# The last pair, the router and the stores of a one-core transformer block rearranged

**Profiler page.** How to read it: one execution, slowest core, us unless ns; L and a number is a source line. 1 busy time by engine, 2 the same in 40 slices (tenths; PEclk the granted TensorE clock), 3 DMA queues, 4 the chain that set the end, 5 groups by cost and what they waited for, 6 DMA issues and landing times.

```text
span 239.2 us, 6882 instructions
## 1 busy us (share of the span) xinstructions
PE 209.0 (87%) x2660; PEld 152.0 (64%) x2660; DVE 159.0 (66%) x352; ACT 122.9 (51%) x261; POOL 95.5 (40%) x232
## 2 busy tenths in 40 slices
PE   2988898989899899899899997987879999999870
PEld 2665676767677687587587675776757765555430
DVE  6483667379589788968968968577742654566550
ACT  0227427575576747846848658647672522233220
POOL 6573155345715816735654572172250002111200
PEclk9999999999999999999999999999979999999996
DMA  6982020036100010010010010010010110112221
GB/s 200 366 292 88 4 88 4 4 121 233 30 16 3 13 37 3 7 41 3 0 43 10 3 33 14 3 31 20 0 34 14 48 27 0 47 64 73 72 67 60
DMA packets 10381, 13.23 MB, mean 55 GB/s; under 512 B 1902, under 2 KB 8558, under 8 KB 10222
## 3 DMA queue, kind: packets, MB, share of 16 engines
q1 hardware_dynamic: 9086, 11.36, 14.7%
q10 hardware_dynamic: 1264, 1.44, 1.9%
HBM read 8.28 MB, written 2.26 MB: 44 GB/s over the span
## 4 chain that ended last, share of the span: by engine, by line
PE 54%; DVE 20%; ACT 12%; issue 8%; DMA 1%; DVEq 1%; ACTq 0%
PE ps L616 10%; PE ps L899 7%; ACT prob L488 5%; PE ps L693 5%; PE ps L759 5%; PE ps L886 5%; DVE mx L997 5%; DVE dif L1005 4%; PE ps L643 3%; PE ps L730 3%; PE ps L791 3%; PE ps L686 2%; PE ps L647 2%; PE ps L711 2%; DMA wt<-in_wtok 1%
## 5 line engine op out<-in xcount | busy, mean ns | idle before, releaser
L373 POOL TENSOR_TENSOR dif<-dif,rc 128x512 f32<-128x512 f32 x32 | 32.9, 1049 | 55.0 <-DVE rc L1031 55.0
L488 ACT COPY prob<-ps 64x512 f32<-64x512 f32 x64 | 37.5, 586 | 29.1 <-PE ps L730 27.9
L997 DVE TENSOR_REDUCE mx<-ps 128x16 f32<-128x1024 f32 x16 | 19.6, 1225 | 23.0 <-PE ps L693 23.0
L616 PE MATMUL ps<-wt,xin 128*128 128x256 f32 x108 | 28.3, 416 | 5.5 <-DMA wt<-in_wtok 4.5
L616 PEld LDWEIGHTS ps<-wt,xin 128*128 128x128 f32 x108 | 21.4, 205 | 10.0 <-DMA wt<-in_wtok 4.5
L411 POOL COPY wsel<-wall 128x129 f32 x16 | 6.3, 393 | 43.9 <-DVE gate L1176 19.8
L598 ACT ACTIVATE hid<-ps,wsel 64x69 f32<-64x69 f32 x32 | 9.9, 314 | 25.8 <-PE ps L886 25.8
L1029 DVE TENSOR_REDUCE total<-dif 128x16 f32<-128x1024 f32 x16 | 19.5, 1217 | 5.2 <-ACT dif L514 5.2
L514 ACT ACTIVATE dif<-dif 128x1024 f32<-128x1024 f32 x16 | 16.9, 1057 | 11.5 <-DVE dif L1005 11.5
L730 PE MATMUL ps<-ident,dif 128*128 128x128 f32 x128 | 20.3, 281 | 2.5 <-issue 2.5
L791 PE MATMUL ps<-wt,ident 128*128 128x256 f32 x86 | 22.1, 399 | 0.0
(11 more groups left out here) (171 smaller groups left out, 384.4 us busy)
## 6 DMA issues: line engine op xcount, KB each, us to landing
xin<-in_patches SPq DMA_DIRECT2D x8, 384.0 KB, 5.5
out_rows<-res SPq DMA_DIRECT2D x8, 276.0 KB
res<-h SPq DMA_DIRECT2D x64, 32.0 KB
wall<-in_experts SPq DMA_DIRECT2D x1, 1540.0 KB, 9.0
h<-in_txt SPq DMA_DIRECT2D x7, 128.0 KB, 4.4
wt<-in_wtok ACTq DMA_DIRECT2D x3, 256.0 KB, 3.6
xin<-in_patches SPq DMA_DIRECT2D x3, 128.0 KB, 3.9
posb<-in_pos_rows SPq DMA_DIRECT2D x1, 256.0 KB, 5.4
```

Of the source, the lines that this page charges most:

```text
L373: pool.tensor_tensor(at, at, by.unsqueeze(3).to_broadcast([P, HQ, 2, QM]), ALU.mult).then_inc(norm_done, 1)
L488: act.copy(prob[0:QM, b % PS, f * HH:(f + 1) * HH, 0:QM], ps[f * QM:(f + 1) * QM, xp_bank(i, s), :].rearrange("p (h q) -> p h q", q=QM))\
L616: last = nc.tensor.matmul(ps[:, bank, 0:C], xin[:, n % XS, k, :], wt[:, k, :], start=(k == 0), stop=(k == KX - 1))
L997: nc.vector.tensor_reduce(mx[:, :].rearrange("p (r c) -> p r c", r=HQ), ps[:, 0:HQ, 0:4 * QM].rearrange("p r (c k) -> p r c k", k=QM), AX_ ...
```

**Starting point.**

| what | value |
|---|---|
| time, median of 3 runs | 239.84 us (239.74 to 240.19) |
| the profiled execution: its own time / its span | 240.92 us / 239.2 us |
| busy: PE, PEld, DVE, ACT, POOL | 209.0, 152.0, 159.0, 122.9, 95.5 us |
| granted TensorE clock, mean | 0.984 |
| POOL L373, normalise half a pair (128x512), mean of one | 1049 ns |
| ACT L488, copy half of a sequence's probabilities (64x512), mean of one | 586 ns |
| DVE L1029, sums of a pair (128x1024), mean of one | 1217 ns |
| DMA of the stores, out_rows<-res | 8 issues of 276.0 KB |

**Reference program.**

```python
def reference(x, txt, ...):
    h = tok(x)                                     # 36 patches per image @ W + b, class token, position: (32, 37, 256)
    h = concatenate([h, txt], axis=1)              # B=32 sequences of T=69 tokens, C=256
    h = h + attn(layernorm(h))                     # latent q, k, v; 16 heads of 16; causal softmax; projection
    h = h + moe(layernorm(h))
    return h

def moe(x):                                        # 8 experts, hidden size 64, one expert for a whole sequence
    z = layernorm(x) * ln_g + ln_b
    z_bn = (mean(z, axis=1) - bn_mean) * rsqrt(bn_var + EPS) * bn_g + bn_b
    probs = softmax(z_bn @ Wr + br)                # one row of 8 for each sequence
    idx = argmax(probs); gate = probs[idx]
    h = relu(z @ W_down[idx] + b_down[idx])
    return (h @ W_up[idx] + b_up[idx]) * gate
```

**Patch.**

- In the loop, ScalarE copies the first half of the probabilities of `(i - 1, 1)` ahead of the exponentials when i is odd; in the last iterations the transposes of the left rows go ahead of the fills, and there are fewer fills.
- The last pair: VectorE normalises its first sequence and GpSimd its second; they are transposed into banks 4 and 0; ScalarE copies the first out and VectorE the second; their weighted values go to banks 2 and 3, and each engine copies its own on.
- The last four row tiles are projected into four banks and pass singly through residual, statistics and aggregation; the square roots are taken in two halves, and ScalarE standardises two of the tiles.
- The router's sums of the last two groups and of the rest and class rows come from matmuls of the standardised rows with 0/1 selection columns; their scale and shift are folded into `zr_scale`, `main_shift` and `raw_shift`. The transposes and scaled copies of those two groups (`transpose_z`, `z_out`) come after it.
- The expert's index is taken from the logits, and the gate is the reciprocal of the sum of exponentials; index and gate are broadcast separately, and VectorE loads one register before its first copy.
- A store is cut by tokens (64 and 5), and the last four sequences are stored as 2, 1 and 1. `h1_last` also releases the last moves into `res` tile by tile.

```diff
...
+    if i == NPAIR - 1 and s == 1:
+        return 0
     return 7 if i % 2 == 0 and s == 1 else 4
 LT, CLS = 2, 3
+PROJ = (1, 7, 5, 0)
+z7 = xh[:, 0, :, :]
+zz = xh[:, 1, :, :]
...
     for g in range(NG):
-        sp.wait_ge(h1_done, g + 1)
         for u in range(2):
+            if g < NG - 1:
+                sp.wait_ge(h1_done, g + 1)
+            else:
+                sp.wait_ge(h1_last, u + 1)
             for s in range(G):
                 move(res[T0 + u * MAIN:T0 + (u + 1) * MAIN, g * G + s, :], h0[s * MAIN:(s + 1) * MAIN, 2 * g + u, :])
-    sp.wait_ge(h1_done, NG + 1)
+    sp.wait_ge(h1_last, LT + 1)
     move(res[1:T0, :, :], h0[:, 2 * NG, :])
-    sp.wait_ge(h1_done, NG + 2)
+    sp.wait_ge(h1_last, CLS + 1)
     move(res[0:1, :, :], h0c[:, :])
-    with sp.Fori(0, NG) as i:
+    def store(seqs):
+        for tokens in (slice(0, QM), slice(QM, T)):
+            sp.dma_start(out[seqs, tokens, :].rearrange("b t n -> t b n"), res[tokens, seqs, :])\
+                .then_inc(stored, 16)
+    with sp.Fori(0, NG - 1) as i:
         sp.wait_ge(out_done, i * G + G)
-        sp.dma_start(out[ds(i * G, G), :, :].rearrange("b t n -> t b n"), res[0:T, ds(i * G, G), :])\
-            .then_inc(stored, 16)
-    sp.wait_ge(stored, 16 * NG)
+        store(ds(i * G, G))
+    for b, n in ((B - G, 2), (B - 2, 1), (B - 1, 1)):
+        sp.wait_ge(out_done, b + n)
+        store(slice(b, b + n))
+    sp.wait_ge(stored, 32 * (NG + 2))
...
+        pool.wait_ge(bn_done, 5)
+        pool.tensor_tensor(zr_scale[:, :], zs_scale[:, :], colp[:, 0, :], ALU.mult).then_inc(bn_done, 1)
+        pool.tensor_tensor(zb_shift[:, :], zs_scale[:, :], colp[:, 1, :], ALU.mult).then_inc(bn_done, 1)
+        pool.wait_ge(bn_done, 7)
+        pool.tensor_scalar(main_shift[:, :], zb_shift[:, :], float(T0), None, ALU.mult).then_inc(bn_done, 1)
+        pool.tensor_scalar(raw_shift[:, :], zb_shift[:, :], float(T), None, ALU.mult).then_inc(bn_done, 1)
+        pool.wait_ge(bn_done, 9)
+        pool.tensor_tensor(main_shift[:, :], main_shift[:, :], zs_shift[:, :], ALU.add).then_inc(bn_done, 1)
+        pool.tensor_tensor(raw_shift[:, :], raw_shift[:, :], zs_shift[:, :], ALU.add).then_inc(bn_done, 1)
...
+            if i < NPAIR - 1 or s == 1:
+                pool.tensor_tensor(at, at, by.unsqueeze(3).to_broadcast([P, HQ, 2, QM]),
+                                   ALU.mult).then_inc(norm_done, 1)
...
+    pool.wait_ge(zsum_done, NG - 2)
+    pool.wait_ge(bn_done, 11)
+    done = (NG - 2) * G
+    for k in range(KC):
+        pool.tensor_scalar(zpre[:, k, 0:done], zsum[:, k, 0:done], zs_scale[:, k:k + 1], main_shift[:, k:k + 1],
+                           ALU.mult, ALU.add).then_inc(pre_done, 1)
+    pool.wait_ge(zh_done, NG - 1)
+    pool.wait_ge(xpose_a, NA)
+    pool.tensor_tensor(zz[:, 0, :], zh[:, 0, :], zh[:, 1, :], ALU.add).then_inc(zz_done, 1)
+    pool.wait_ge(zh7_done, 2)
+    pool.tensor_tensor(zz[:, 1, :], z7[:, 0, :], z7[:, 1, :], ALU.add).then_inc(zz_done, 1)
     pool.wait_ge(l_wall, 16)
-    pool.wait_ge(r_dve, 10)
+    pool.wait_ge(r_dve, 6)
...
+    def y_first_of_last():
+        act.wait_ge(pv_mm, B - 1)
+        y_in = ps[:, 2, 0:2 * T].rearrange("p (f t) -> p f t", f=2)
+        act.copy(ytile[:, :, NG - 1, :, 2 * MAIN:3 * MAIN], y_in[:, :, T0:T].rearrange("p f (u x) -> p f u x", u=2))
+        act.copy(yrest[:, :, :, B - 2], y_in[:, :, 0:T0]).then_inc(y_cp, 1)
...
             probs_out(i - 1, 0)
+        if i % 2 == 1:
+            probs_out(i - 1, 1, range(1))
         if i < NPAIR:
             exps(i)
-        else:
-            act.activation(table_probe[:, :], ones_row[0:1, 0:1], ACT.Sqrt)
-        if i > 0:
-            probs_out(i - 1, 1)
+        if 0 < i < NPAIR:
+            probs_out(i - 1, 1, range(i % 2, 2))
         if i < NPAIR:
...
             act.wait_ge(l_cols, 48)
-        if i % 2 == 0 and g >= 2:
+        if i % 2 == 0 and 2 <= g < NG:
             z_out(g - 2)
...
             latents_out(g + 2)
-        if i > 0:
+        if 0 < i < NPAIR:
             y_out(i - 1)
-    act.wait_ge(aggr_c, NG + 2)
-    act.activation(sdc[:, :], mvc[:, :, 1], ACT.Sqrt, bias=eps2_col[:, :], scale=1.0 + EPS).then_inc(sqrt_c, 1)
+    y_first_of_last()
+    act.activation(table_probe[:, :], ones_row[0:1, 0:1], ACT.Sqrt)
+    for half in range(2):
+        slots = slice(2 * half, 2 * half + 2)
+        act.wait_ge(aggr_c, NG + 1 + 2 * half)
+        act.activation(sdc[:, slots], mvc[:, slots, 1], ACT.Sqrt, bias=eps2_col[:, :], scale=1.0 + EPS)\
+            .then_inc(sqrt_c, 1)
+        if half == 0:
+            act.wait_ge(negated, 1)
+            act.wait_ge(xpose_a, NA)
+            for u in range(2):
+                act.activation(z7[:, u, :], h0[:, 2 * NG - 2 + u, :], ACT.Identity, bias=neg_mean[:, u:u + 1],
+                               scale=rsc[:, u:u + 1]).then_inc(zh7_done, 1)
     act.activation(table_probe[:, :], ones_row[0:1, 0:1], ACT.Exp)
-    z_out(NG - 1)
-    act.wait_ge(xpose_c, NG + 1)
+    act.wait_ge(xpose_r, 1)
     for k in range(KC):
-        act.activation(z4[:, k, :, 1:T0], ps[:, 5, k * P:(k + 1) * P].rearrange("p (r b) -> p b r", r=REST),
-                       ACT.Identity, bias=colp[:, 1, k:k + 1], scale=colp[:, 0, k:k + 1]).then_inc(zT_cp, 1)
-    act.wait_ge(xpose_c, NG + 2)
+        act.activation(z4[:, k, :, 1:T0], ps[:, 0, k * P:(k + 1) * P].rearrange("p (r b) -> p b r", r=REST),
+                       ACT.Identity, bias=colp[:, 1, k:k + 1], scale=colp[:, 0, k:k + 1]).then_inc(zr_done, 1)
+    act.wait_ge(r_dve, 4)
+    act.activation(ex[:, :], ps[0:B, 7, 0:EXPERTS], ACT.Exp, bias=ntop[:, :], accum_out=exs[:, :])\
+        .then_inc(r_act, 1)
+    act.wait_ge(xpose_r, 2)
     for k in range(KC):
         act.activation(z4[:, k, :, 0:1].rearrange("p b o -> p (b o)"),
-                       ps[:, 0, k * B:(k + 1) * B], ACT.Identity, bias=colp[:, 1, k:k + 1],
-                       scale=colp[:, 0, k:k + 1]).then_inc(zT_cp, 1)
-    act.wait_ge(r_dve, 3)
-    act.activation(ex[:, :], ps[0:B, 0, 0:EXPERTS], ACT.Exp, bias=ntop[:, :], accum_out=exs[:, :])\
-        .then_inc(r_act, 1)
+                       ps[:, 1, k * B:(k + 1) * B], ACT.Identity, bias=colp[:, 1, k:k + 1],
+                       scale=colp[:, 0, k:k + 1]).then_inc(zr_done, 1)
...
         relu(b, b % G, first=(b < G))
+        if b == G - 1:
+            z_out(NG - 2)
+        elif b == 2 * G - 1:
+            z_out(NG - 1)
...
     def transpose_probs(i, s):
-        pe.wait_ge(norm_done, 2 * i + s + 1)
         bank = xp_bank(i, s)
-        if bank == 7:
+        if i < NPAIR - 1:
+            pe.wait_ge(norm_done, 2 * i + s + 1)
+        elif s == 0:
+            pe.wait_ge(norm_last, 1)
+        else:
+            pe.wait_ge(norm_done, B - 1)
+        if bank == 0:
+            pe.wait_ge(sub_done, NPAIR)
+        elif bank == 7:
             pe.wait_ge(lsub_done, i // 2 + 1)
...
             pe.wait_ge(zeros_done, 2 + 2 * i)
-        if i > 0:
+        if 0 < i < NPAIR - 1:
             pe.wait_ge(y_cp, i)
+        if i == NPAIR - 1:
+            pe.wait_ge(sub_done, NPAIR)
         if i % 2 == 0:
...
             b = 2 * i + s
-            pe.wait_ge(prob_cp, 4 * i + 2 * s + 2)
+            if b < B - 1:
+                pe.wait_ge(prob_cp, 4 * i + 2 * s + 2)
+            else:
+                pe.wait_ge(prob_last, KC)
             for f in range(KC):
-                at = (2 * s + f) * T
+                bank, at = (7, (2 * s + f) * T) if i < NPAIR - 1 else (2 + s, f * T)
                 for h in range(2):
                     for r in range(HQ):
-                        last = nc.tensor.matmul(ps[r * VS:(r + 1) * VS, 7, at:at + T],
+                        last = nc.tensor.matmul(ps[r * VS:(r + 1) * VS, bank, at:at + T],
                                                 vz[:, i % RING, s * HH + f * HQ + r, h * VS:(h + 1) * VS],
...
     def transpose_z(g):
-        pe.wait_ge(zh_done, g + 1)
-        pe.wait_ge(h1_done, g + 1)
+        pe.wait_ge(zh_done, min(g + 1, NG - 1))
+        if g < NG - 1:
+            pe.wait_ge(h1_done, g + 1)
+        else:
+            pe.wait_ge(zh7_done, 2)
+        bank = {NG - 2: 4, NG - 1: 5}.get(g, 6)
         for u in range(2):
...
                 c = (2 * k + u) * P
-                last = nc.tensor.transpose(ps[:, 6, c:c + P], zh[:, u, k * P:(k + 1) * P], ident[:, :])
+                z = zh[:, u, k * P:(k + 1) * P] if g < NG - 1 else z7[:, u, k * P:(k + 1) * P]
+                last = nc.tensor.transpose(ps[:, bank, c:c + P], z, ident[:, :])
         last.then_inc(xpose_c, 1)
...
             pe.wait_ge(lat_cp, NG)
-        if i >= NPAIR - 3:
-            fill(4 if i % 2 else 2, 5)
         if i % 2 == 1:
             transpose_left(g)
-        if i % 2 == 0 and g >= 2:
+        if i >= NPAIR - 3:
+            fill(2 if i < NPAIR else 1, 5)
+        if i % 2 == 0 and 2 <= g < NG:
             transpose_z(g - 2)
...
-    fill(2, 5)
-    project(NG - 1, 0)
```

(168 more changed lines are left out.)

**Forecast.** The prediction took the kernel as latency-bound where changed, engines waiting on one another and finally on a store. Gains of 3.5 (loop), 7.2 (drain) and 3.2 us (tail) sum to 13.9, shaded to 13: 226.8 us, between 222.5 and 231.5.

**Effect.** Change in run time: -5.0%.

The kernel took 228.16 us (median of 4 runs, 226.50 to 228.88) against 240.01 us for the kernel before (239.74 to 240.38): the ratio of the means is 0.9495, with a 95% interval of 0.9442 to 0.9549. The profiled execution took 228.27 us with a span of 226.6 us. The forecast was 226.8 us, between 222.5 and 231.5.

The account below looks back on a forecast made before the run.

Parts of the forecast that it names:

- Loop: Loop over pairs: one 0.59 us copy fits ScalarE's 0.77 us idle time in eight odd iterations; three quarters reaching PE, 3.5 us.
- Last pair: Drain, to the end of the last weighted values: sharing normalising, copies and banks moves it from 181.4 to 177.2, 4.2 us.
- Router's sums and single tiles: Drain, before the router: scaled copies and sums leave the router's path, 3.1 us; single tiles give about 0.6 us.
- The clock: Drain: 2 us taken off the gain for a lower clock and new waits, with fewer fills leaving PE short gaps.
- Shorter router: Router's input to first down matmul: shorter router with one register load gives 1.3 of 5.2 us.
- Stores: Tail after the last gated add: a last store of one sequence, cut for more engines, leaves 3.8 of 7.0 us; 3.2 us.
- Experts' stage: Experts' stage, between drain and tail: stays PE-bound at its 33 us, no gain.
- The way to the other side: Clock falls to half in the drain and stays there far into the experts' stage: 241.5 us; slower given 0.03.

**Why the prediction was right.**

The time fell by 11.9 us, from 240.01 to 228.16 us, where 13 were forecast, and it lies in the range. Most of it has two causes that runs show one by one: ScalarE copies half a sequence's probabilities in time that it had spent idle (with that undone alone the kernel took 232.74 us, 4.6 more), and the stores are cut at 64 of 69 tokens (with that undone alone 233.22 us, 5.1 more). With both undone the kernel took 238.42 us, 2.0 less than the kernel before that was timed with it (240.39 us). The forecast of the sum was partly luck, because its parts missed in both directions: the router's path gained nothing, and the loop, the tail and the experts' stage gave more than forecast. In the traces the gain comes from three places in about equal shares: the loop over the pairs (4.2 us), the stores at the end (3.8 us), and the last pair itself, ahead of the router (3.8 us). The part of the change that is the largest in code, the router's sums by matmuls with the tiles handed over singly, gave nothing in this trace.

- **Loop: a half copy put into ScalarE's idle 0.77 us, 3.5 us forecast, 4.16 us measured.** The mechanism was right. With the copy alone put back behind the exponentials the last exponential came 3.26 us later, each two pairs took 19.32 instead of 18.83 us (0.49 of the 0.59 us of a copy, where three quarters were forecast), and the kernel took 232.74 us. The other 0.9 us of the loop came in the last iterations, where the transposes of the left rows went ahead of the fills and there are fewer fills: the 1.23 us that ScalarE had waited for those transposes are gone. The forecast had counted that wait inside the 3.5 us; order and number of the fills were not tried apart.
- **Last pair: normalising, copying and banks shared between two engines, 4.2 us forecast, 3.84 us measured.** From the last exponential to the end of the last weighted values it took 7.12 instead of 10.96 us. This part was read off the trace and not taken away by itself, and some of it is the clock and not the rearrangement. In the kernel before, ScalarE's last copy was done at 179.26 us, but TensorE came to the weighted values only at 180.19, behind fills and transposes that took 1.71 and 1.11 us at a clock of 0.50. At full clock the same two pieces took 1.06 and 0.67 us in that trace, so by my estimate 0.9 of the 3.84 us came from a fall that the changed kernel did not have there.
- **Router's sums and single tiles, 3.7 us forecast, 0.28 us lost.** This is the step that failed. The forecast subtracted the scaled copies and reductions (3.1 us) without adding up the series that replaces them (ScalarE's standardised tiles 1.10 us, GpSimd's sum 0.73, the selection matmuls 0.69, VectorE's scaling 0.48), and without asking what VectorE does in program order ahead of the tiles. With both losses named next repaired, this stretch took 10.49 us against 12.40 before: a gain of 1.9 us and not 3.7, half a microsecond of the rest being a fill of the repair itself. The two losses took that 1.9 us and 0.3 more. The first is a wait: VectorE started GpSimd's root for group 6 only behind its copy of the last probabilities, and stood still for 1.57 us for that root while the first tile's projection was done. Starting it earlier moved the first tile 1.2 us forward, and the kernel took 225.36 us. The second is the clock, told next.
- **The clock, 2 us allowed for it and for all new waits together.** TensorE was idle from 180 to 181 us, and the granted clock was 0.50 from 181.5 to 191.8 us; the late transposes, eight passes, took 1.90 us in it. Five fills in the gaps brought the kernel to 225.67 us, and three fills with the earlier root to 224.09 us, with the clock at 1.00 throughout the drain of its trace. From the last exponential to the first down matmul the forecast had 9.2 us of gain before this allowance, and the trace 3.7 us (24.78 after 28.49 us), so 5.5 us were missing and not 2. The two repairs brought back 3.5 of them (21.27 us), and 4.1 us of the time. Of the other 2.0, 1.8 are the gain ahead of the router that was missing even with both repairs, as above.
- **Shorter router, 1.3 us forecast, 0.15 us measured.** The shortening is real but was covered by the half clock: from the first logits matmul to the first down matmul it took 5.13 us before, 4.98 us after, and 3.65 us in the kernel with both repairs and full clock, 1.5 us less than before. VectorE's register load is part of it: 1.20 us for four registers before, 0.41 us for one there.
- **Stores, 3.2 us forecast, 3.81 us measured.** The forecast left open how much the cut by tokens gives. Nothing was gained at the end without it: with stores over 69 tokens and the last four sequences still stored as 2, 1 and 1, the tail was 7.8 us and the kernel took 233.22 us. Stores over 69 tokens kept the DMA share at 0.19 and moved about 70 GB/s; cut at 64 they reached shares of 0.9 and 190 GB/s. The Trainium skill, page "DMA: Bandwidth & Descriptors", section "Why a DMA increments its semaphore by 16 and not by 1", says that a copy is split over the largest number of engines up to 16 that divides the slowest dimension on both of its sides; that is 3 for 69 and 16 for 64, and the measured share of 0.19 agrees with 3 of 16. A whole group of 276 KB at 70 GB/s takes about 4.0 us, no less than four sequences take in the experts' stage (4 times 0.96 us), so the queue was full to the end and small last stores could not help.
- **Experts' stage, no change forecast, 0.92 us less measured.** In the kernel before, VectorE was idle 1.72 us before one selected weight copy behind its register loads; after, the longest such wait is 0.72 us. Why is open; no run was made for it.

The way to the other side that the forecast named, half clock through the drain and far into the experts' stage, did begin: the stretch at 0.50 was three times as long as before (10.2 against 3.4 us). But it ended within the first sequence of the experts' stage, and five fills against it were worth 2.5 us, far from the 12 that a slower kernel would have needed. With the half copy put back it did reach far into that stage, to 200.6 us, and even that execution took 234.17 us.

With the half copy and the stores both undone, the new drain by itself left the kernel at 238.42 us against 240.39. The three parts, 4.6, 5.1 and 2.0 us, add up to nearly the 11.9 measured; the last is known only to between 1.0 and 3.9 us.

**What to carry to other kernels.**

When a change takes a chain of operations off the critical path, write down the whole chain that replaces it, each engine's program order included, before subtracting; here a series over ScalarE, GpSimd, TensorE and VectorE took the old one's place, and of 3.7 us forecast 1.9 were left when all else was repaired. Where fills are cut along with waits, look for idle stretches of TensorE of a microsecond and read the granted clock behind them: here it stayed up behind some, and behind one it was half for 10.2 us, which cost more than the idle time itself. Look at the DMA share during stores: a steady 0.19 with a full queue said here that few engines carried them, and the cut at 64 tokens was worth 5.1 us, where smaller last transfers without it gave nothing.

**What the runs showed of the hardware.**

- An idle stretch of TensorE of 1.22 us, after ten microseconds with busy shares between 0.76 and 1.00, was followed by 10.2 us at a granted clock of 0.50, eight of them with TensorE fully busy. Its length does not decide it alone. In the same trace TensorE was idle for 1.05 us ahead of the weighted values of the pair before the last (167.7 to 168.75 us), and the clock stayed at 1.00 for twelve microseconds more. With the half copy put back it was idle there for 1.66 us, and the clock was 0.50 from 173.3 to 176.7 us; with half copy and stores both undone it was idle for the same 1.66 us at the same place, and the clock stayed at 1.00.
- In the kernel with five more fills a fall came at 185.5 us, although in the twelve microseconds ahead of it the busy share of none was below 0.88, and lasted 3.4 us; I cannot say what set it off.
- Much of the spread goes with the clock: the changed kernel's executions had spans of 224.8, 226.4, 226.6 and 227.2 us at mean clocks of 0.983, 0.975, 0.976 and 0.967, while the one with both repairs stayed between 223.83 and 224.33 us, at mean clocks of 0.997 to 1.000.
